# Routed rows only: the mixture of experts of a four-stage transformer block, moved behind the two rounds

## The chip, the cores and the metric

The kernel runs on one core of a Trainium2 chip. The metric is the device time of one launch in microseconds (us); lower is better. A core has a tensor engine (TensorE, PE in the rows, with its weight loads as PEld), a vector engine (VectorE, DVE), a scalar engine (ScalarE, ACT), a general engine (GpSimd, POOL) and a queue engine that mostly issues transfers (SyncE, SP). They run their own instruction lists and meet only at semaphores.

## The reference, cut to what matters

The input is x, 4 batches of 512 tokens of 128 features, all float32. Four blocks are added to x one after the other: cross attention, a two-layer local-attention transformer, an autocorrelation attention, and a causal-attention block with a mixture of experts. Only the last part is touched:

```python
gate_logits = nx2 @ gate_W                       # 128 -> 8 experts
topk_vals, topk_idx = top_k(gate_logits, 2)
dense_gates = one_hot(topk_idx, 8) weighted by softmax(topk_vals)
for e in range(8):                               # every expert on every token
    h = gelu(nx2 @ fc1_w[e].T + fc1_b[e])        # 128 -> 512
    y = h @ fc2_w[e].T + fc2_b[e]                # 512 -> 128
    moe_out += y * dense_gates[..., e:e + 1]     # 0 for six experts of eight
x = x + moe_out
```

There are 2048 tokens, each with two experts of non-zero gate: 4096 (token, expert) pairs carry weight out of 16384.

## The kernel before, in words

A hardware loop (`nc.Fori`) makes two rounds of the same instructions. Each round takes two batches, called streams, and takes them through stages A to D. On each engine the function `alternate` lays out the instructions of the two streams in turns: one step of stream 0, one step of stream 1, as the `yield` statements cut them. Nothing is decided at run time; this written order and the semaphores set all timing. `Ring` hands out banks of the accumulator memory (PSUM) and the semaphores that say full and free; `Marks` are counting semaphores of a stream.

At the end of stage D, with `nT` the normalized tokens turned to features by tokens, the steps are "D gate" (logits), "D peak" (VectorE finds the two best experts of each token; `lrep` holds a 1 for each chosen expert), "D up", "D g", "D b2" (gates turned, and gates times the second biases), and eight steps ("D e", e). For each expert TensorE makes 4 products of 128x512 (`up`, through `product`, line 428) into the two S banks; ScalarE adds the bias, applies Gelu and writes `hid` (line 1002); TensorE makes 4 x 4 products of 128x128 from it (`tokens`, line 438); VectorE multiplies by the gate and adds to y (line 1392), and last adds y to x (line 1397). So a (stream, expert) pair costs 4 wide and 16 narrow products, whatever the routing. Expert weights come in 512 KB transfers on SP's queue into four slots of `place[0]`. SP then stores x, waits until it has landed, and all engines meet at a barrier; GpSimd clears the round's semaphores; a second barrier ends the round.

A float32 product appears in the trace as two MATMUL records and two LDWEIGHTS records, a float32 transpose as one of each.

Of the kernel before, what the change touches and what calls it, by code (L numbers as in the profile page):

```python
# [1 line left out]

# [4 lines left out]
F32 = mybir.dt.float32  # L7
ACT = mybir.ActivationFunctionType
# [15 lines left out]
EXPERT_SLOTS = 4  # L24
# [19 lines left out]
       ("dwo", P), ("dbo", P), ("gate", EXPERTS), ("fc2b", P), ("fc1b", EXPERTS * FC)])  # L44
CONSTS = [("ident", P), ("nident", P), ("headmask", HEADS), ("ind", HEADS), ("nind", HEADS), ("local", 2 * P),
          ("causal", P), ("pick", 2), ("rot", TILES * 2 * 2 * LHD), ("dft", TILES * SEQ), ("idft", TILES * SEQ)]
# [17 lines left out]
PLACES = [max(LAYER_COLS, 2 * TILES * SEQ, EXPERT_SLOTS * 2 * FFN), max(LAYER_COLS, WTOTAL - WCOL["ln1w"][0])]  # L64
# [71 lines left out]
class Stream:  # L136


    def __init__(self, index, sem, sb, psum):
# [15 lines left out]
        region = sb("region" + s, [P, REGION])  # L155
# [56 lines left out]
        self.hid = region[:, 0:2 * FC * SEQ].rearrange("p (a c n) -> p a c n", a=2, c=FC)  # L212
# [38 lines left out]
        def marks(name, keys):  # L251
            return Marks(sem, name + s, keys)
# [26 lines left out]
        self.finished = marks("finished", ["D"])  # L279
        self.mask_scaled = marks("mask_scaled", ["A"])  # L280
# [11 lines left out]
def program(nc, x_dram, ctxT_dram, mask_dram, weights_dram, experts_dram, consts_dram, out_dram, last_stage="D"):  # L292
    with ExitStack() as stack:
# [33 lines left out]
        experts = place[0][:, 0:EXPERT_SLOTS * 2 * FFN].rearrange("p (s n) -> p s n", s=EXPERT_SLOTS)  # L327
        rot_base = c("rot").rearrange("p (t q a d) -> p t q a d", t=TILES, q=2, a=2)
        rot = [sb("rot", [P, TILES, 2, 2, LHD])[:], rot_base]
        streams = [Stream(i, sem, sb, psum) for i in range(STREAMS)]  # L330
# [5 lines left out]
        expert_in = [sem(f"expert_in{i}") for i in range(EXPERT_SLOTS)]  # L336
# [9 lines left out]
        consts_in = sem("consts_in")  # L346

# [22 lines left out]
        with nc.Block() as block:  # L370
# [7 lines left out]
            def _(dve):  # L378
# [15 lines left out]
                v.tensor_copy(causal16[:], c("causal"))  # L394


        with nc.Fori(0, BATCH // STREAMS) as round_no:
            with nc.Block() as block:
                @block.tensor
                def _(pe):  # L400
# [55 lines left out]
                    def stream_program(st):  # L456
# [315 lines left out]

                        def up(e):
                            pe.wait_ge(expert_in[e % EXPERT_SLOTS], 16 * (e // EXPERT_SLOTS + 1))
                            for n in range(FC):
                                product(st, ("D f1", e, n), [(experts[:, e % EXPERT_SLOTS, n * P:(n + 1) * P], nT[:])], ring=S)

                        up(0)
                        yield "D up"
# [6 lines left out]
                        for e in range(EXPERTS):  # L786
                            if e + 1 < EXPERTS:
                                up(e + 1)
                            for n in range(FC):
                                pe.wait_ge(*S.emptied(("D f1", e, n)))  # L790
                            fc2 = experts[:, e % EXPERT_SLOTS, FFN:].rearrange("p (c d) -> p c d", c=FC)
                            tokens(st, ("D f2", e), lambda t: [(st.hid[:, e % 2, n, t * P:(t + 1) * P], fc2[:, n, :])
                                                               for n in range(FC)])
                            yield ("D e", e)
# [4 lines left out]
                def _(act):  # L799
                    def stream_program(st):  # L800
# [195 lines left out]
                        fc1b = w("fc1b").rearrange("p (e c) -> p e c", e=EXPERTS)  # L996

                        def hidden(e):
                            for n in range(FC):
                                key = ("D f1", e, n)  # L1000
                                act.wait_ge(*S.filled(key))
                                nc.scalar.activation(st.hid[:, e % 2, n, :], S.bank(key), ACT.Gelu, bias=fc1b[:, e, n:n + 1]  # L1002
                                                     ).then_inc(S.empty(key), 1)

                        hidden(0)
                        yield "D up"
                        yield "D g"
                        nc.scalar.activation(st.gT[:], turned("D g")[0:EXPERTS, :], ACT.Copy).then_inc(T.empty("D g"), 1)
                        yield "D b2"
                        for e in range(EXPERTS):  # L1010
                            if e + 1 < EXPERTS:
                                if e:
                                    act.wait_ge(*M.filled(("D f2", e - 1)))
                                hidden(e + 1)
                            yield ("D e", e)
# [4 lines left out]
                def _(dve):  # L1020
# [9 lines left out]
                    def stream_program(st):  # L1030
# [341 lines left out]
                        link(v.tensor_tensor(lrep[:, :, 0:8], lrep[:, :, 0:8], logit[:, :, 0:8], ALU.not_equal))  # L1372
                        yield "D peak"
                        dve.wait_ge(*st.selection_exps.done("D"))
# [5 lines left out]
                        yield "D up"  # L1380
# [4 lines left out]
                        dve.wait_ge(*st.selection.done("D"))  # L1385
                        for e in range(EXPERTS):
                            key = ("D f2", e)
                            if e:
                                dve.wait_ge(*M.emptied(("D f2", e - 1)))
                            src = made(key)  # L1390
                            for t in range(TILES):
                                last = v.scalar_tensor_tensor(out=y[:, t], in0=src[:, t * P:(t + 1) * P], scalar=st.gates[:, t, e:e + 1],  # L1392
                                                              in1=y[:, t], op0=ALU.mult, op1=ALU.add)
                            last.then_inc(M.empty(key), 1)
                            yield ("D e", e)
                        dve.wait_ge(*M.emptied(("D f2", EXPERTS - 1)))
                        v.tensor_tensor(x[:], x[:], y[:], ALU.add).then_inc(st.finished.sem, 1)

# [3 lines left out]
                def _(pool):  # L1402
# [26 lines left out]
                    def stream_program(st):  # L1429
# [128 lines left out]
                        for name in ("n2", "gate", "peak", "up", "g", "b2"):  # L1558
                            yield "D " + name
                        for e in range(EXPERTS):  # L1560
                            yield ("D e", e)
# [4 lines left out]
                def _(sp):  # L1566
# [37 lines left out]
                    if last_stage == "D":  # L1604

                        for st in streams:
                            sp.wait_ge(*st.M.filled(("B w2", 1)))
                            sp.wait_ge(*st.biased.done(("B", 1)))
                        a = WCOL["ln1w"][0]
                        sp.dma_start(place[1][:, 0:WTOTAL - a], weights_dram[:, a:]).then_inc(causal_in, 16)  # L1610

                        for st in streams:
                            sp.wait_ge(*st.M.filled("C out"))

                        for e in range(EXPERTS):
                            if e >= EXPERT_SLOTS:
                                for st in streams:
                                    sp.wait_ge(*st.M.filled(("D f2", e - EXPERT_SLOTS)))
                            sp.dma_start(experts[:, e % EXPERT_SLOTS, :], experts_dram[e]).then_inc(expert_in[e % EXPERT_SLOTS], 16)
                    for st in streams:  # L1620
# [9 lines left out]
                        sp.dma_start(batches(out_dram, st)[bass.ds(round_no, 1), :, :].rearrange("o (t p) d -> p (o t) d", p=P),  # L1630
# [159 lines left out]
```

## Time and profile before

| | |
|---|---|
| median of 3 runs | 1436.32 us (1434.22 to 1447.89) |
| the profiled execution | 1437.38 us |
| its span, first to last instruction | 1435.8 us |
| mean granted TensorE clock | 0.911 of 2.4 GHz |
| busy: PE, DVE, ACT, POOL | 1175.1, 746.0, 561.3, 337.7 us |
| transfers | 35.78 MB, mean 25 GB/s |

Busy time is the sum of the instructions' own durations on an engine. It says nothing of which engine another one waits for. Stages have different limits, so a stage is read by itself: the trace can be asked for the busy time of each engine between two moments, for groups of instructions by line, and for the instructions in order of time.

### The profile page before, as it was taken

What the parts mean: (1) busy time and instruction counts of PE and PEld (TensorE: products, weight loads), DVE (VectorE), ACT (ScalarE), POOL (GpSimd) and SP (SyncE); (2) the same over time, 40 slices, a digit from 0 to 9 for tenths busy, and PEclk for the clock granted to TensorE, in tenths of its full rate; (3) what the DMA queues carried; (4) which work ended last, traced back from release to release, by engine and by line L of the source; (5) the groups of instructions that cost most, each with busy time, mean ns of one, the idle gap of its engine ahead of it and who ended that gap; (6) DMA issues with size and microseconds to landing.
All of it is one profiled execution on the core that took longest, in us unless ns stands there. A gap on an engine that the chain in (4) does not pass through costs nothing. (4 is left out here: it accounts for less than half of the span.)

```text
span 1435.8 us, 22667 instructions
## 1 busy us (share of the span) xinstructions
PE 1175.1 (82%) x8504; PEld 729.1 (51%) x8504; DVE 746.0 (52%) x2220; ACT 561.3 (39%) x1416; POOL 337.7 (24%) x440
## 2 busy tenths in 40 slices
PE   5877877787886889899858778778788868898997
PEld 3553564465534333566635535645565433345666
DVE  6877835863436932411267787348534369323112
ACT  2644653554111046333236346445631110463332
POOL 4016503621302024000040174135213020240000
PEclk9998999998887989899969989998988868998999
DMA  5001101100001000000040011021000010000100
GB/s 180 2 2 30 24 1 68 29 16 1 18 0 59 1 1 1 1 30 30 15 156 2 1 30 24 1 74 31 9 1 18 5 55 1 1 2 0 30 30 15
DMA packets 15823, 35.78 MB, mean 25 GB/s; under 512 B 4192, under 2 KB 8288, under 8 KB 14944
## 3 DMA queue, kind: packets, MB, share of 16 engines
q1 hardware_dynamic: 15712, 34.29, 7.6%
q8 instruction: 70, 1.15, 0.3%
q14 instruction: 41, 0.34, 0.1%
HBM read 25.78 MB, written 1.05 MB: 19 GB/s over the span
## 5 line engine op out<-in xcount | busy, mean ns | idle before, releaser
L428 PE MATMUL ps<-normal,place 128*128 128x512 f32 x384 | 193.6, 643 | 0.0
L438 PEld LDWEIGHTS ps<-place,region 128*128 128x128 f32 x1472 | 169.7, 192 | 15.8 <-issue 14.4
L438 PE MATMUL ps<-place,region 128*128 128x128 f32 x1472 | 170.5, 275 | 0.0
L428 PE MATMUL ps<-place,hT 128*128 128x512 f32 x224 | 123.9, 680 | 28.5 <-DVE normal L1161 26.7
L1002 ACT ACTIVATE region<-ps,place 128x512 f32<-128x512 f32 x128 | 88.0, 687 | 128.6 <-PE ps L428 125.9
L1392 DVE SCALAR_TENSOR_TENSOR y<-ps,gates,y 128x128 f32<-128x128 f32 x128 | 36.0, 344 | 183.1 <-PE ps L438 183.1
L428 PEld LDWEIGHTS ps<-normal,place 128*128 128x128 f32 x384 | 72.1, 206 | 93.2 <-issue 50.0
L1434 POOL TENSOR_SCALAR small<-mv 128x4 f32<-128x4 f32 x32 | 7.4, 230 | 469.2 <-DVE mv L1040 469.2
L1481 POOL TENSOR_TENSOR rn<-rn,mhalf 128x8 f32<-128x8 f32 x64 | 112.4, 1756 | 5.3
L831 ACT ACTIVATE probs<-probs,nm 128x77 f32<-128x77 f32 x256 | 88.5, 347 | 61.4 <-DVE nm L1132 61.1
L419 PE MATMUL ps<-cs,probs 128*77 128x128 f32 (+1 forms) x512 | 78.9, 290 | 31.7 <-ACT probs L859 20.2
L1328 DVE TENSOR_REDUCE region<-ps 128x2 f32<-128x768 f32 (+3 forms) x88 | 91.9, 1119 | 13.1 <-PE ps L704 13.1
L419 PEld LDWEIGHTS ps<-cs,probs 128*77 128x77 f32 (+1 forms) x512 | 64.7, 154 | 57.9 <-ACT probs L859 24.7
L428 PEld LDWEIGHTS ps<-place,hT 128*128 128x128 f32 x224 | 42.4, 212 | 81.2 <-DVE normal L1161 47.0
L980 ACT ACTIVATE probs<-ps 128x1024 f32<-128x1024 f32 (+3 forms) x44 | 28.4, 705 | 140.5 <-PE ps L727 140.5
L419 PE MATMUL ps<-cs,normal 128*128 128x128 f32 x112 | 28.0, 398 | 59.2 <-DVE normal L1045 22.5
L859 ACT ACTIVATE probs<-ps,nm 128x128 f32<-128x128 f32 x256 | 73.4, 413 | 5.0 <-DVE nm L1181 5.0
L727 PE MATMUL ps<-region 32*128 32x128 f32 (+3 forms) x512 | 72.3, 500 | 3.3 <-DVE region L1330 2.8
L1340 DVE COPY region<-ps 64x512 f32<-64x512 f32 x32 | 22.0, 689 | 94.1 <-PE ps L740 93.6
L704 PE MATMUL ps<-region 32*128 32x128 f32 (+3 forms) x512 | 59.8, 546 | 0.0
L853 ACT ACTIVATE region<-ps 128x512 f32<-128x512 f32 x64 | 38.5, 601 | 53.6 <-PE ps L428 53.4
L1550 POOL TENSOR_SCALAR_AFFINE_SELECT probs<-probs 128x256 f32<-128x256 f32 x44 | 17.7, 408 | 163.4 <-ACT probs L980 162.4
(215 smaller groups left out, 2077.2 us busy)
## 6 DMA issues: line engine op xcount, KB each, us to landing
place<-experts_in SPq DMA_DIRECT2D x16, 512.0 KB, 3.9
region<-region SPq DMA_DIRECT2D x56, 130.0 KB, 2.3
place<-weights SPq DMA_DIRECT2D x4, 1668.0 KB, 11.4
place<-constants SPq DMA_DIRECT2D x2, 2048.0 KB, 7.6
wt<-weights SPq DMA_DIRECT2D x2, 640.0 KB, 6.1
place<-weights SPq DMA_DIRECT2D x2, 600.0 KB, 3.8
x<-x_in SPq DMA_DIRECT2D x4, 256.0 KB, 3.6
cs<-constants SPq DMA_DIRECT2D x2, 512.0 KB, 5.1
```

The source lines that it names most:

```text
L419: last = nc.tensor.transpose(bank[0:cols, i * at:i * at + rows], source(i), ident[0:rows, 0:rows])
L428: last = nc.tensor.matmul(bank[0:rows, 0:cols], lhsT, rhs, start=(i == 0), stop=(i == len(terms) - 1))
L438: last = nc.tensor.matmul(bank[:, t * cols:(t + 1) * cols], lhsT, rhs, start=(i == 0), stop=(i == len(pairs) - 1))
L704: last = nc.tensor.matmul(banks[:, b, j * wide:(j + 1) * wide], st.qD[rows(s), g // 2, t * P:wide], st.kD[rows(s), g, 0:wide], start=False ...
L727: last = nc.tensor.matmul(banks[:, b, k * P:SEQ], st.kD[rows(s), g, k * P:(k + 1) * P], st.qD[rows(s), g // 2, k * P:SEQ], start=True, sto ...
L831: last = nc.scalar.activation(row, row, ACT.Exp, bias=st.nm[:, i % 2, n:n + 1], accum_out=st.sums_of[:, t % 2, 4 * g + n:4 * g + n + 1])
L853: nc.scalar.activation(st.sq[:, j, :], st.Q.bank(key), ACT.Square).then_inc(st.squares.sem, 1)
L859: last = nc.scalar.activation(st.probs[:, e, n * P:(n + 1) * P], st.R.bank(key)[:, n * P:(n + 1) * P], ACT.Exp, bias=st.nm[:, e, n:n + 1])
L1002: nc.scalar.activation(st.hid[:, e % 2, n, :], S.bank(key), ACT.Gelu, bias=fc1b[:, e, n:n + 1]).then_inc(S.empty(key), 1)
L1328: v.tensor_reduce(out, src, X_AXIS, ALU.max, negate=True).then_inc(st.K.empty(key), 1)
L1392: last = v.scalar_tensor_tensor(out=y[:, t], in0=src[:, t * P:(t + 1) * P], scalar=st.gates[:, t, e:e + 1], in1=y[:, t], op0=ALU.mult, op1 ...
L1481: g.tensor_tensor(rn, rn, mhalf[:, 0:8], ALU.pow).then_inc(st.norms.sem, 1)
```

## The change

Inside a round the experts are not computed. In a new step "D rank" TensorE multiplies the chosen-expert flags with a triangular and an all-ones matrix, which gives each token its place in the list of its expert. VectorE works out, for each token, the two row numbers in a table `rows` in device memory (`slots`) and the two gates, in some 18 small instructions per stream. GpSimd copies the normalized tokens twice into `st.rows` (130 wide: 128 features, gate, target row) and issues 8 indirect transfers per stream that scatter them to `rows`, 128 rows each. With the second stream it waits for all 16, and advances the token numbers. SP loads all eight first matrices (2 MB, `up`) and all eight second matrices (2.1 MB, `down`) in one transfer each. x, with "D b2" added, goes to a buffer `part` in place of the output. At the end of a round GpSimd also executes `dma_reset` on one semaphore.

Behind the two rounds stands a new block, `expert_blocks`, written out for 39 blocks of 128 table rows. 39 is the most that 4096 pairs in 8 lists can fill; spare blocks run on unused rows. Each block does: SP reads the table row of the block's start into a register (`value_load`) and loads 128 rows; TensorE transposes them; VectorE reads the expert number into a register, copies that expert's first matrix (128x512) into one of two buffers, and applies the norm's weight and bias; TensorE makes 4 products of 128x128; ScalarE four Gelus of 128x128; TensorE reads the expert number into a register and makes 4 accumulating products straight out of `down`; VectorE multiplies by the gate; GpSimd reads the expert number too, copies 4 bias columns and the 128 target numbers, and scatters the 128 result rows with an indirect transfer into `routed`. At last `part` and the two halves of `routed` are loaded, added and stored in four quarters.

```diff
 inside a round, step "D rank" (VectorE; every link() waits for the instruction itself)
+    link(v.tensor_copy(st.offs[:, 0, :], taken[:]))
+    for t in range(TILES - 1):
+        link(v.tensor_tensor(st.offs[:, t + 1, :], totals[:, t, :], st.offs[:, t, :], ALU.add))
+    v.tensor_tensor(taken[:], totals[:, TILES - 1, :], st.offs[:, TILES - 1, :], ALU.add)
+    v.tensor_tensor(st.slot_of, ranks, st.offs, ALU.add).then_inc(M.empty("D rank"), 1)
...
+    v.tensor_reduce(st.rows[:, :, :, P], st.mine, X_AXIS, ALU.add).then_inc(st.row_gates.sem, 1)
 inside a round (GpSimd)
+    for i in range(TOP):
+        g.tensor_copy(st.rows[:, i, :, 0:P], st.ntok)
...
+    pool.wait_ge(*st.row_gates.done("D"))
+    for t in range(TILES):
+        for i in range(TOP):
+            g.indirect_dma_start(rows_dram, bass.IndirectOffsetOnAxis(st.slots[:, i, t:t + 1], 0), st.rows[:, i, t, :], None,
+                                 bounds_check=SPARE - 1, oob_is_err=False).then_inc(scattered, 16)
+    if st.index == STREAMS - 1:
+        pool.wait_ge(scattered, 16 * STREAMS * TOP * TILES)
 behind the rounds (SyncE)
+    sp.wait_ge(pads_ready, 1)
+    for e in range(EXPERTS):
+        row = nc.sync.value_load(numbers[0:1, e:e + 1], min_val=0, max_val=SPARE - P)
+        sp.dma_start(rows_dram[bass.ds(row, P), :], nothing[:]).then_inc(padded, 16)
...
+    for b in range(BLOCKS):
+        row = nc.sync.value_load(starts[0:1, b:b + 1], min_val=0, max_val=SPARE)
+        if b >= AHEAD:                                  # AHEAD = 6
+            sp.wait_ge(rows_turned, b - AHEAD + 1)
+            sp.wait_ge(results_ready, b - AHEAD + 1)
+            sp.wait_ge(targets_ready, b - AHEAD + 1)
+        sp.dma_start(rows[:, b % AHEAD, :], rows_dram[bass.ds(row, P), :]).then_inc(rows_in[b % AHEAD], 16)
 (TensorE)
+    for i in range(BLOCKS + 3):
+        if i < BLOCKS:
+            pe.wait_ge(rows_in[i % AHEAD], 16 * (i // AHEAD + 1))
...
+            nc.tensor.transpose(turned[i % 2][:, 0:P], rows[:, i % AHEAD, 0:P], ident).then_inc(rows_turned, 1)
+        b = i - 2       # first products, 4 of 128x128, wait for inputs_ready, up_ready, hidden_ready of b - 2
...
+        b = i - 3
+            e = nc.tensor.value_load(experts[0:1, b:b + 1], min_val=0, max_val=EXPERTS - 1)
+            pe.wait_ge(hidden_ready, b + 1)
...
+            for n in range(FC):
+                last = nc.tensor.matmul(made[b % 2][:, 0:P], hid[:, b % 2, n * P:(n + 1) * P],
+                                        down[:, bass.ds(e, 1), n * P:(n + 1) * P].rearrange("p a d -> p (a d)"),
+                                        start=(n == 0), stop=(n == FC - 1))
 (VectorE)
+    for i in range(BLOCKS + 4):
+        e = nc.vector.value_load(experts[0:1, i:i + 1], min_val=0, max_val=EXPERTS - 1)
+        if i >= 2:
+            dve.wait_ge(hidden_made, i - 1)
+        v.tensor_copy(w1[:, i % 2, :], up[:, bass.ds(e, 1), :].rearrange("p a n -> p (a n)")).then_inc(up_ready, 1)
+        dve.wait_ge(rows_turned, i + 1)
+        v.tensor_scalar(xT[:, i % 2, :], turned[i % 2][:, 0:P], w("ln2w"), w("ln2b"), ALU.mult, ALU.add).then_inc(inputs_ready, 1)
+        b = i - 4
+        dve.wait_ge(results_made, b + 1)
...
+        v.tensor_scalar(result[:, b % 3, :], made[b % 2][:, 0:P], rows[:, b % AHEAD, P:P + 1], None, ALU.mult
 (GpSimd)
+    for i in range(BLOCKS + 4):
+        e = nc.gpsimd.value_load(experts[0:1, i:i + 1], min_val=0, max_val=EXPERTS - 1)
...
+        g.tensor_copy(bias[:, i % 3, :], down[:, bass.ds(e, 1), FFN:DOWN].rearrange("p a n -> p (a n)")).then_inc(down_ready, 1)
...
+        g.tensor_copy(targets[:, i % AHEAD:i % AHEAD + 1], rows[:, i % AHEAD, P + 1:ROW]).then_inc(targets_ready, 1)
+        b = i - 4
+        pool.wait_ge(results_ready, b + 1)
...
+        g.indirect_dma_start(routed_dram, bass.IndirectOffsetOnAxis(targets[:, b % AHEAD:b % AHEAD + 1], 0), result[:, b % 3, :], None,
```

## Rows read from the trace of the kernel before

**Rows 1.** The page, part 1: busy us, share of the span, instructions

```profile
PE 1175.1 (82%) x8504; PEld 729.1 (51%) x8504; DVE 746.0 (52%) x2220; ACT 561.3 (39%) x1416; POOL 337.7 (24%) x440
```

**Rows 2.** The page, part 4: the chain that ended last, by line

```profile
PE ps L428 12%; PE ps L438 7%; PE ps L419 3%; DVE region L1328 2%; PE ps L727 2%; ACT probs L859 2%; POOL rn L1481 2%; PE ps L740 1%; PE ps L573 1%; DVE probs L1127 1%; PE ps L539 1%; PE ps L704 1%; DVE normal L1045 1%; DVE probsT L1119 1%; ACT region L879 0%
```

**Rows 3.** Busy time by stretch: length, engines with counts, clock, transfers

```profile
591.00:715.00 124.00, 121.27 (x666) 83.00 (x665) 23.94 (x96) 46.44 (x68) 0.00 (x0) 0.98 0.05 18
...
1306.00:1431.00 125.00, 122.15 (x666) 83.23 (x665) 23.99 (x96) 46.44 (x68) 0.00 (x0) 0.98 0.06 18
573.00:591.00 18.00, 11.77 (x80) 11.00 (x80) 11.18 (x57) 2.98 (x5) 2.53 (x4) 0.84 0.00 1
```

**Rows 4.** Groups by line and shape, 591 to 715 us: busy us, mean ns

```profile
L428 PE MATMUL ps<-normal,place 128*128 128x512 f32 x128 | 63.3, 624 | 0.0
L438 PE MATMUL ps<-place,region 128*128 128x128 f32 x512 | 59.4, 275 | 0.0
```

**Rows 5.** Timeline inside the experts: start us, length us, instructions

```profile
603.81 3.89 PE L428 MATMUL ps<-normal,place 128*128 128x512 f32 x8
...
607.53 3.73 PE L438 MATMUL ps<-place,region 128*128 128x128 f32 x32
...
611.10 3.79 PE L428 MATMUL ps<-normal,place 128*128 128x512 f32 x8
```

**Rows 6.** Timeline: float32 transposes of stage D

```profile
573.57 3.69 PE L754 MATMUL ps<-cs,region 128*128 128x128 f32 x32 [1.42 <-issue]
```

**Rows 7.** Timeline: choice of experts ready, ends of both rounds, the next load

```profile
593.13 0.19 DVE L1372 TENSOR_TENSOR lrep<-lrep,logit 128x32 f32<-128x32 f32 x1
593.35 0.19 DVE L1375 TENSOR_TENSOR gex<-gex,lrep 128x32 f32<-128x32 f32 x1
...
713.79 1.28 DVE L1397 TENSOR_TENSOR x<-x,y 128x512 f32<-128x512 f32 x2
714.50 0.99 SPq L1630 DMA_DIRECT2D x_result<-x  x2
720.35 0.41 SPq L1583 DMA_DIRECT2D x<-x_in  x1
...
1429.67 1.28 DVE L1397 TENSOR_TENSOR x<-x,y 128x512 f32<-128x512 f32 x2
```

**Rows 8.** Groups by line and shape, VectorE: busy us, mean ns

```profile
L1348 DVE TENSOR_TENSOR normal<-ps,rsumD 128x128 f32<-128x128 f32 x16 | 4.7, 292 | 0.5
L1280 DVE TENSOR_SCALAR ew<-ew,top 16x512 f32<-16x512 f32 x4 | 1.9, 474 | 0.1
```

**Rows 9.** Timeline, ScalarE: three activations of 128x128 in a row

```profile
291.28 0.88 ACT L859 ACTIVATE probs<-ps,nm 128x128 f32<-128x128 f32 x3
```

**Rows 10.** Groups by line and shape, GpSimd: busy us, mean ns

```profile
L1481 POOL TENSOR_TENSOR rn<-rn,mhalf 128x8 f32<-128x8 f32 x64 | 112.4, 1756 | 5.3
L1434 POOL TENSOR_SCALAR small<-mv 128x4 f32<-128x4 f32 x32 | 7.4, 230 | 469.2 <-DVE mv L1040 469.2
L1420 POOL TENSOR_TENSOR cs<-cs,wt 128x256 f32<-128x256 f32 x4 | 2.9, 734 | 0.2
```

**Rows 11.** Timelines of VectorE and of GpSimd at one moment

```profile
732.13 1.58 DVE L1094 TENSOR_TENSOR region<-region,cs 128x1232 f32<-128x1232 f32 x1
...
732.49 1.81 POOL L1420 TENSOR_TENSOR rot<-cs,wt 128x256 f32<-128x256 f32 x1
```

**Rows 12.** Transfers by issue: count, KB each, median us to landing

```profile
region<-region SPq DMA_DIRECT2D x56, 130.0 KB, 2.3
...
place<-constants SPq DMA_DIRECT2D x2, 2048.0 KB, 7.6
...
x_result<-x SPq DMA_DIRECT2D x4, 256.0 KB, 2.5
...
ctxT<-ctxT_in SPq DMA_DIRECT2D x4, 38.5 KB, 3.3
```

More of the change, by code:

```diff
@@ L210, in __init__ @@
         self.top = sb("top" + s, [HEADS, 24])
-        self.hid = region[:, 0:2 * FC * SEQ].rearrange("p (a c n) -> p a c n", a=2, c=FC)
+        self.rows = part(0, TOP, TILES, ROW)
+        at = TOP * TILES * ROW
+        self.offs = part(at, TILES, EXPERTS)
+        self.slot_of = part(at + 32, TILES, EXPERTS)
+        self.mine = part(at + 64, TOP, TILES, EXPERTS)
+        self.ends = part(at + 128, TOP, TILES)
+        self.slots = stack.enter_context(nc.sbuf_tensor("slots" + s, [P, TOP, TILES], U32))
         self.logit = sb("logit" + s, [P, TILES, 16])
@@ L771, in stream_program @@
                         yield "D peak"
[L773 to L779, printed above, removed]
+                        pe.wait_ge(*st.chosen.done("D"))
+                        reuse(M)
+                        bank = M.take("D rank")
+                        chosen = st.lrep[:, :, 0:EXPERTS]
+                        n = TILES * EXPERTS
+                        for i, name in enumerate(("earlier", "ones")):
+                            last = nc.tensor.matmul(bank[:, i * n:(i + 1) * n].rearrange("p (t e) -> p t e", t=TILES), c(name), chosen,
+                                                    start=True, stop=True)
+                        last.then_inc(M.fill("D rank"), 1)
+                        yield "D rank"
                         pe.wait_ge(*st.selection.done("D"))
@@ L785, in stream_program @@
                         yield "D b2"
[L786 to L794, printed above, removed]
+                        yield "D rows"
                     alternate("pe", stream_program)
@@ L995, in stream_program @@
                         yield "D peak"
[L996 to L1006, printed above, removed]
+                        yield "D rank"
+                        nc.scalar.activation(st.gT[:], turned("D g")[0:EXPERTS, :], ACT.Copy).then_inc(T.empty("D g"), 1)
                         yield "D g"
[L1008 removed]
                         yield "D b2"
[L1010 to L1015, printed above, removed]
+                        yield "D rows"
                     alternate("act", stream_program)
@@ L1384, in stream_program @@
                         dve.wait_ge(*M.emptied("D b2"))
[L1385 to L1396, printed above, removed]
                         v.tensor_tensor(x[:], x[:], y[:], ALU.add).then_inc(st.finished.sem, 1)
+                        yield "D rows"
                     alternate("dve", stream_program)
@@ L1613, in _ @@
                             sp.wait_ge(*st.M.filled("C out"))
[L1615 to L1619, printed above, removed]
+                        sp.dma_start(up, up_dram.rearrange("p (e n) -> p e n", e=EXPERTS)).then_inc(up_in, 16)
+                        sp.wait_ge(*streams[0].M.filled("D wo"))
+                        sp.dma_start(down, down_dram.rearrange("p (e n) -> p e n", e=EXPERTS)).then_inc(down_in, 16)
                     for st in streams:
@@ L1637, in program @@
             assert [s.num for s in batch_sems] == list(range(first, first + n))
+            nc.gpsimd.dma_reset(range(scattered.num, scattered.num + 1))
             nc.gpsimd.sem_clear(range(first, first + n))
             nc.all_engine_barrier()
+        if last_stage == "D":
+            with nc.Block() as block:
+                expert_blocks(block)
 def constants():
@@ L1666, in constants, with same @@
     put("pick", (r // HD == a) | (r == 16 + a))
+    put("earlier", part[:, None] < part[None, :])
+    put("ones", np.ones((P, P)))
+    def same(v):
+        return np.broadcast_to(np.asarray(v, np.float32).reshape(1, -1), (P, np.size(v)))
+    put("first_slot", same(np.arange(EXPERTS) * SLOTS + 1))
+    put("block_no", same(np.arange(BLOCKS)))
+    put("block_at", same(np.arange(TOKENS // P) * P))
+    put("upto", same(np.tril(np.ones((EXPERTS, EXPERTS)))))
+    put("token", part[:, None] + P * np.arange(TILES)[None, :])
+    put("nowhere", TOP * TOKENS + part)
     half = np.arange(0, LHD, 2, dtype=np.float32)
```

223 lines of the change are left out of this document (200 added, 23 removed).

## The prediction

> **What bounds the kernel now.** The page first: TensorE is busy 82% of the span [rows 1], and the two costliest lines of the chain that ended last are its wide and narrow products, 12% and 7% [rows 2]. That is a mean over stages, so I asked for the busy time by stretch. From the choice of experts to the last addition, 591 to 715 us, TensorE is busy 121.3 of 124 us at a granted clock of 0.98; the second round's stretch reads the same; GpSimd does nothing there, VectorE 24 us [rows 3]. The groups name the work: 128 records of 512 columns, 512 of 128 [rows 4]. The timeline gives the beat: the wide products of one (stream, expert) pair start at 603.81, those of the next at 611.10, with 3.73 us for 32 narrow records between [rows 5]. So the experts are bound by TensorE, 7.2 us a pair, 16 pairs a round. What takes work off TensorE there shortens the kernel, until something else sets the beat.
>
> **What is removed.** The chosen experts stand at 593.3, the last addition of the round ends at 713.79 + 1.28 = 715.07, the store is issued about 0.5 and lands 2.5 later: 718.1 [rows 7, 12]. The second round's stretch is 1 us longer [rows 3, 7].
>
> **What a round gets.** VectorE's chain of some 18 small linked instructions costs 0.22 us each (593.13 to 593.35 [rows 7]): 3.8 us per stream. The first stream's slots stand at 597.1, the second's near 601. TensorE's two small products and the second-bias step lie beside it. GpSimd's copies of the tokens (4 of 512 columns, about 1 us each after 1.47 for 256 columns doubled from 0.73 [rows 10]) fall into a stretch where it is busy 2.5 of 18 us [rows 3]: nothing; without that cover, 4 us a round. The loads of both matrices, 2 MB at 7.6 us each [rows 12], are issued by SP long before, and only the store of x stands behind them: nothing. Then come 16 indirect transfers on GpSimd, one after the other. No row shows one. Below stands SP's issue, hardware-made, 0.5 us [rows 7]; above, GpSimd's dearest instruction, 1.76 us [rows 10]. As GpSimd has 128 addresses to write, I take 1.2, about the middle. 597.1 + 16 x 1.2 = 616.3, landing 2.5: 618.8, and 0.7 for the token addition and the reset: 619.5. Saved: 98.5 in the first round, 99.4 in the second, together 198 us.
>
> **The blocks behind the rounds.** Each engine has a beat of its own, and the longest counts.
>
> *Register loads.* TensorE, VectorE, GpSimd and SP each load one per block, and the engine's list stands still behind it. No row shows one. Below: nothing. Above: the shortest transfer there and back, 2.3 us [rows 12]. It is a read of one word by the sequencer, nearest to an issue of 0.5 [rows 7]; with the arithmetic for the address I take 0.8. The Trainium skill (DMA: Bandwidth & Descriptors, Latency and other measured facts) gives a `tensor_load` floor of about 0.6 us; by it every beat would be 0.2 shorter and the total some 10 us lower.
>
> *TensorE.* A narrow record takes 3.73 / 32 = 0.117 [rows 5], a transpose 3.69 / 32 = 0.115 [rows 6]: 16 x 0.117 + 0.115 = 1.98 us at full clock. In the stretch before the experts, where TensorE is busy 65%, the clock was 0.84, in the experts 0.98 [rows 3]; I take 0.9, so 2.2 us. With the register load 0.8, behind which the fourth step waits, and 0.2 for waits: **3.2 us**.
>
> *GpSimd.* Register 0.8, two small copies 0.46 [rows 10], scatter 1.2, waits 0.3: 2.8.
>
> *VectorE.* Register 0.8, the matrix copy 0.47, two instructions of 128 columns 0.29 each [rows 8], waits 0.3: 2.2. *ScalarE.* Three activations take 0.88, four 1.12 [rows 9].
>
> *The row buffers.* SP reloads a buffer when the result of block b - 6 has been made, which is in step b - 2; so two beats must hold: products and hand-over 1.3, VectorE's copy, norm and result 1.05, hand-over 0.2, a transfer of 65 KB, between 2.3 and 3.3, say 2.8 [rows 12]. 5.4 / 2 = 2.7; at 3.3 it would be 2.9. Not the longest, but near.
>
> So the loop runs at TensorE's 3.2 us: 40 x 3.2 = 128, and 3 for the two short first steps: 131.
>
> *Ahead of the loop.* SP fills eight pads: (0.8 + 0.55) x 8 = 11 us, with VectorE's 15-odd small instructions beside it; whole load and landing 3; first register load and row transfer 3.6: 18 us. *Behind it.* Result, scatter and landing, 4 us. The merge reads 2 MB (7.6), with eight issues of 0.5 partly beside it, adds the last quarter (about 1.3), stores it (2.5) and reaches the end; with latencies, 15 us.
>
> **The sum.** Against the profiled execution's own 1437.4 us (span 1435.8; the rest lies around it; the median is 1436.3, 1 us lower): 1437.4 - 198 + 18 + 131 + 4 + 15 = **1407 us**, 2% faster. TensorE's own work on the experts falls from 2 x 115 us to 39 x 2 = 77, but most of the gain is given back: to registers, scatters, fill and drain. Of the remaining 29 us the beat decides: 40 steps, so a beat of 3.9 breaks even and each 0.1 costs 4 us.
>
> **The rivals.**
>
> *The registers are dear (slower).* A load costs TensorE what a transfer takes, 2.3. For: the list of an in-order engine can't go on without the value, and the matrix is chosen by it. Against: it moves one word, where the 2.3 is for 128 partitions. Its beat is 2.2 + 2.3 + 0.2 = 4.7, 60 us more; the pads cost 12 more: 1479. It decides from a load of 1.5 us, where the beat reaches 3.9.
>
> *TensorE runs at its lower clock (slower).* The blocks are strings of short products with gaps; at 1.2 GHz the 1.98 becomes 3.96, the beat 5.0: 1407 + 72 = 1479. For: the clock of 0.84 at 65% busy says that part of that stretch was at 1.2 GHz. Against: no working stage stayed low [rows 3], and at the lower clock the engine would be busy 80% of the beat, near what the experts show at 0.98.
>
> *GpSimd sets the beat (about the same).* Each scatter costs 1.76 as its power instruction does, and VectorE's copy holds it up. For: the 256-column product on GpSimd took 1.81 us beside a VectorE instruction that reads two tiles of SBUF, which ran until 733.71, against 0.73 elsewhere [rows 10, 11]: 1.1 us of waiting. 0.8 + 0.46 + 1.76 + 0.3 + 0.47 = 3.8, 24 us more; the rounds 2 x 16 x 0.56 = 18 more: 1449. By the Trainium skill (SBUF, on the trap "DVE blocks DMA") a float32 copy by VectorE from SBUF to SBUF locks GpSimd out while it writes descriptors; by that rule, with which the rows of GpSimd's wait agree as far as locking goes, the copy's 0.47 is the least that a scatter under it loses, and the time is this rival's.
>
> *Registers and scatters are cheap (much faster).* Both at 0.5 or so: the row buffers set the beat at 2.8, 16 less; rounds 2 x 16 x 0.5 = 16 less, less yet at the pads: 1373 to 1380. For: both are small requests. Against: four engines read registers in every block.
>
> *It doesn't save what it says.* 39 blocks always run, filled or not: 4992 rows for 16384, so the work falls by 3.3 whatever the routing. I give this nothing of its own.
>
> **How the numbers follow.** Forecast 0.38, dear registers 0.15, low clock 0.12, GpSimd 0.15, cheap 0.15, something within a per cent between them 0.05. About 1% is what this measurement can tell from no change, so faster means below 1422: 0.38 + 0.15 = 0.53. Within 1%: GpSimd's and the rest, 0.20. Slower: 0.27. The predicted time is the forecast's, 1407. For the range: 1376 takes in nearly all of the cheap case, and 1468 takes in GpSimd's and the gentler half of the two slow ones, which leaves 0.2 out. The forecast's own range is 1390 to 1422 (beats of 2.8 to 3.5).
>
> **What would show it.** In the changed kernel's trace: 16 GpSimd transfers spaced 1.2 us at each round's end, the rounds' pause reached about 98 us earlier; then 39 starts of a transpose spaced 3.2 us, TensorE idle by "issue" about 0.8 in each, clock near 0.9. If GpSimd sets the beat, VectorE and SP wait on it for results or for buffers, and TensorE waits for rows; if SP does, rows arrive last at the transpose. If the starts stand 4.7 apart with a long "issue" gap at the fourth step, the registers are dear. I am wrong outright if the beat exceeds 3.9, or if the fixed pieces (18, 4, 15) are together over 60 us.

## The result, and the profile after

The changed kernel takes 1372.57 us in the median of 4 runs (1368.13 to 1374.07), the kernel before 1436.26 beside it: 64 us or 4.4% less by these medians; the ratio of the runs is 0.953 (0.949 to 0.958). The forecast was 1407 with a range from 1376 to 1468; the direction was right, the size was not, and the time lies 3 us below the range.

The page, part 1, and the part of part 6 with the rows' transfers (count, KB each, median us to landing):

```profile
PE 1030.8 (75%) x7903; PEld 653.1 (48%) x7903; DVE 771.4 (56%) x2293; ACT 516.5 (38%) x1443; POOL 428.2 (31%) x607
...
region<-rows SPq DMA_DIRECT2D x39, 65.0 KB, 1.8
```

TensorE lost 144 us of work against [rows 1], and of that 64 reached the total. The timeline around the end of the first round and the start of the blocks (start, length, engine, line, idle before and what ended it) says where the rest of the round's time stands:

```profile
586.42 1.11 DVE L1235 TENSOR_SCALAR normal<-y,mv,rstd 128x128 f32<-128x128 f32 x4 [0.31 <-POOL rstd L1635]
587.76 1.71 DVE L1235 TENSOR_SCALAR normal<-y,mv,rstd 128x128 f32<-128x128 f32 x4 [0.23 <-POOL rstd L1635]
...
592.18 0.19 DVE L1550 COPY logit<-ps 128x32 f32<-128x32 f32 x1 [2.72 <-PE ps L649]
...
600.38 1.25 POOL L1768 DMA_INDIRECT rows<-region,slots  x1 [9.14 <-issue]
601.93 0.98 POOL L1768 DMA_INDIRECT rows<-region,slots  x1 [0.30 <-issue]
...
620.25 0.97 POOL L1768 DMA_INDIRECT rows<-region,slots  x1 [0.30 <-issue]
622.63 0.22 POOL L1772 TENSOR_SCALAR token<-token 128x4 f32<-128x4 f32 x1 [1.40 <-DMA rows<-region,slots]
626.73 0.40 SPq L1795 DMA_DIRECT2D x<-x_in  x1
...
1244.06 0.35 SPq L464 DMA_DIRECT2D rows<-nothing  x1
...
1249.58 0.43 DVE L570 COPY region<-place 128x512 f32 x1 [1.05 <-issue]
...
1253.51 0.43 SPq L469 DMA_DIRECT2D region<-part  x1
1255.74 5.86 SPq L478 DMA_DIRECT2D region<-rows  x6
...
1259.39 0.66 PE L499 MATMUL ps<-cs,region 128*128 128x128 f32 x2 [36.69 <-DMA region<-rows]
```

The 16 scatters are an unbroken chain on GpSimd, most of them 0.97 us busy and 0.30 of issue. The first load of the second round, which stood at 720.35 [rows 7], stands at 626.73. The last piece of the block's timeline:

```profile
1352.05 1.15 PE L517 MATMUL ps<-region 128*128 x8 [0.44 <-ACT region L530]
...
1354.37 0.97 POOL L605 DMA_INDIRECT routed<-region,targets  x1 [0.41 <-issue]
1356.54 3.65 SPq L484 DMA_DIRECT2D region<-routed  x8
```

So the profiled execution (span 1369.6, its own time 1371.3) divides like this; the blocks begin at 1244.1, which is 191.7 before the old span's end at 1435.8:

| | forecast | trace |
|---|---|---|
| saved in the two rounds | 198 | 191.7 |
| block start to first transpose | 18 | 15.3 |
| first transpose to last scatter | 131 | 95.0 |
| last scatter to the merge's first load | 4 | 2.2 |
| merge | 15 | 13.1 |
| total | 1407 | 1371.3 |

The forecast counted its 131 to TensorE's last product, which ends at 1353.20; divided there, the two middle rows of the trace read 93.8 and 3.3.

Busy time by stretch: length, then PE, PEld, DVE, ACT, POOL with counts, granted clock, share of the DMA engines, GB/s.

```profile
591.00:640.00 49.00, 15.00 (x62) 11.72 (x61) 18.82 (x99) 4.56 (x8) 22.61 (x25) 0.50 0.32 105
...
1265.00:1345.00 80.00, 70.95 (x580) 66.81 (x579) 34.98 (x102) 38.74 (x137) 43.41 (x99) 1.00 0.20 52
```

Inside the blocks TensorE is busy 71 of 80 us, at its full 2.4 GHz: a clock of 1.00, where 0.9 was taken. VectorE and GpSimd are about half free. What the missing 9 us are, the line of the 39 transposes and the engines' waits between 1265 and 1345 us tell (us in total, times, longest):

```profile
L499 PEld LDWEIGHTS ps<-cs,region x39: 137/141/230, 1259.4 to 1345.8; 128*128 128x128 f32 x39
...
PEld ps L499 <- DMA region<-rows: 12.2, 17, 1.5
...
PE ps L499 <- DMA region<-rows: 8.1, 13, 1.3
...
PE ps L499 <- ACT region L530: 0.9, 3, 0.3
```

From 1259.4 to 1345.8 are 38 beats of **2.27 us** (forecast: 3.2). TensorE's waits for rows make 8.1 of the 9 us, and they stand in about every second beat: 17 waits of the weight loads, 13 of the products. (The expectation of the first experiment below speaks of 58 us over 33 steps; that adds up the two instruction lists, PE and PEld, and holds the 36.7 us before the loop.) One pair of beats:

```profile
1322.85 0.33 PE L499 MATMUL ps<-cs,region 128*128 128x128 f32 x1 [1.16 <-DMA region<-rows]
...
1323.02 1.06 PE L507 MATMUL ps<-region 128*128 128x128 f32 x8
...
1323.92 1.15 PE L517 MATMUL ps<-region 128*128 x8
...
1324.22 0.43 DVE L570 COPY region<-place 128x512 f32 x1 [2.28 <-PE ps L507]
...
1324.89 0.34 DVE L578 TENSOR_SCALAR region<-ps,region 128x128 f32<-128x128 f32 x1
...
1327.18 0.33 PE L499 MATMUL ps<-cs,region 128*128 128x128 f32 x1 [0.21 <-DMA region<-rows]
```

Step i's transposes start at 1322.85; VectorE copies a matrix when step i's first products have ended, and makes a result only as third instruction after them (1324.89 to 1325.23); only then may SP reload a buffer, and the transpose of step i + 2 starts at 1327.18, when that load has landed. SP's own waits in 1265 to 1345 us say the same (us in total, times, longest):

```profile
SPq L477 <- DVE region L578: 44.1, 31, 5.6
```

The cycle spans two beats, and one wait in a pair is enough to fill it up. And the register load, from the sequencer's records (ns, lowest/median/highest):

```profile
L512 PEldq TENSOR_LOAD <-experts x39: 295/307/495, 1261.7 to 1350.7; - x39
L512 PEldq FUSED_REGOPS  x39: 151/151/165, 1262.2 to 1351.0; - x39
L512 PEldq SEQ_ASSERT  x39: 18/18/28, 1262.4 to 1351.2; - x39
```

It exists, and from the start of its first record to the end of its last are 0.59 us in the median of the 39 (0.58 to 0.71), not far from the 0.8 taken; but TensorE's second products, which stand behind it, have hardly any "issue" idle time in front of them in all 80 us (0.2 us, once). So the theory after the result, **A**: the loop runs at the pace of the row buffers, and TensorE's sequencer loads the register while the array still works on products queued ahead of it. The rival **B** is the prediction's: the load stands in TensorE's path, and something else was over-estimated.

### The profile page after: what moved, and what is told of

Same layout as the page of the kernel before. It is cut to its first block and busy times, and to the rows that moved or that the text cites. A ratio compares the mean times of both kernels' runs of the same rounds, so it can differ in the third digit from the quotient of the medians.

```text
span 1369.6 us, 22837 instructions
## 1 busy us (share of the span) xinstructions
PE 1030.8 (75%) x7903; PEld 653.1 (48%) x7903; DVE 771.4 (56%) x2293; ACT 516.5 (38%) x1443; POOL 428.2 (31%) x607
## 5 line engine op out<-in xcount | busy, mean ns | idle before, releaser
L639 PE MATMUL ps<-normal,place 128*128 128x512 f32 x128 | 67.9, 689 | 0.0
L530 ACT ACTIVATE region<-ps,region 128x128 f32<-128x128 f32 x156 | 44.6, 369 | 56.2 <-PE ps L507 54.3
L1371 DVE TENSOR_REDUCE nm<-ps 128x4 f32<-128x512 f32 x64 | 41.2, 685 | 28.9 <-PE ps L750 28.9
L1309 DVE COPY probsT<-ps 77x512 f32<-77x512 f32 x64 | 43.3, 676 | 23.0 <-PE ps L630 22.8
L1680 POOL TENSOR_SCALAR rn<-ss 128x8 f32<-128x8 f32 x64 | 18.5, 289 | 112.2 <-DVE ss L1343 112.2
L1343 DVE TENSOR_REDUCE ss<-region 128x8 f32<-128x512 f32 x64 | 43.5, 680 | 17.6 <-ACT region L1058 17.1
```

Source lines behind the costliest of these rows:

```text
L530: last = nc.scalar.activation(hid[:, b % 2, n * P:(n + 1) * P], hidden[b % 2][:, n * P:(n + 1) * P], ACT.Gelu, bias=bias[:, b % 3, n:n + 1])
L639: last = nc.tensor.matmul(bank[0:rows, 0:cols], lhsT, rhs, start=(i == 0), stop=(i == len(terms) - 1))
L1309: v.tensor_copy(st.probsT[0:CTX, u % 2, :], made(key, T)[0:CTX, :]).then_inc(T.empty(key), 1)
L1343: v.tensor_reduce(st.ss[:, i % 2, 8 * j:8 * j + 8], st.sq[:, j].rearrange("p (h d) -> p h d", d=LHD), X_AXIS, ALU.add).then_inc(st.sums.se ...
L1371: v.tensor_reduce(nm[:, e, :], scores, X_AXIS, ALU.max, negate=True).then_inc(st.maxima.sem, 1)
```

## Experiments

Medians below; the runs of one group shared a chip and its runs of the kernel before. Beats are the first to the last transpose, divided by the beats between.

**More row buffers.** Theory A says that eight buffers in place of six free the loop.

```diff
-AHEAD = 6
+AHEAD = 8
```

> Eight row buffers in place of six (AHEAD 8); nothing else differs. Theory A (the cycle of the row buffers sets the beat: a transfer is issued only when the result two beats earlier has been made, and takes 1.8 us or more to land): the chain then has four beats for it, TensorE's waits for rows (58 us over 33 steps in the changed kernel) vanish, and the beat falls from 2.27 us to the next engine's, about 2.0 to 2.1: 6 to 10 us off the 1372.6, so 1363 to 1367. Rival B (the register load in front of TensorE's fourth step sets the beat): no change, 1372.

1351.80 us (1351.17 to 1352.25), ratio 0.943 (0.941 to 0.944). The beat is 1.84 us, and once the loop has filled, TensorE is never idle:

```profile
1260.00:1320.00 60.00, 59.88 (x537) 59.77 (x536) 31.50 (x94) 36.14 (x128) 39.41 (x92) 1.00 0.24 65
```

The weight loads, too, are busy 59.77 of the 60 us, so that the register load, which is still there, leaves no gap before the second products. The buffers were the bound, and what comes next is TensorE's own work: a steady beat of 1.89 us (eight records 0.89, eight 0.89, a transpose 0.107). The 1363 to 1367 expected was too high: no other engine held the beat at 2.0 to 2.1.

**The same cycle broken elsewhere.** Six buffers as before, but VectorE makes block i - 4's result at the top of its step, ahead of the matrix copy, so that the buffer comes free about a microsecond earlier.

```diff
 (VectorE) for i in range(BLOCKS + 4):
+    b = i - 4
+    ...  wait for results_made, make the result, signal results_ready
     if i < BLOCKS:
         e = nc.vector.value_load(...)
         v.tensor_copy(w1[...], up[...])
         v.tensor_scalar(xT[...], turned[...], ...)
-    b = i - 4
-    ...
```

> VectorE's instruction that makes the result of block b - 4 stands first in its step, ahead of the matrix copy and of the norm, with six row buffers as in the changed kernel. In the changed kernel it stands behind the copy, which waits for TensorE's first products of the same step; SP's row transfer waits for the result. Theory A (the row buffers' cycle): the result comes about 1.2 us earlier in a step, the two beats hold the transfer, and the beat falls to TensorE's own 1.89 us (seen with eight buffers) or a little over: 12 to 15 us off 1372.6, so 1357 to 1361. Rival C (eight buffers helped by something else than the time of the reload, say the spread of the buffers over memory): no change, 1372.

1354.17 us (1351.92 to 1360.77), ratio 0.941 (0.937 to 0.944), beat 1.84. The waits for rows are the start-up alone:

```profile
  DMA region<-rows: 37.2, 2
```

This is 3 us under the 1357 to 1361 expected. Two different edits that touch the same cycle give the same gain, and this one leaves the buffers where they were. The cycle is the cause.

**No register load on TensorE.** Every block takes expert 0's second matrices, at a fixed address; the products' number and shapes stay.

```diff
-    e = nc.tensor.value_load(experts[0:1, b:b + 1], ...)
-    down[:, bass.ds(e, 1), n * P:(n + 1) * P]...
+    down[:, 0, n * P:(n + 1) * P]
```

> TensorE reads the second matrix of expert 0 in every block, at a fixed address, with no register load (the other experts' second matrices are left out of the computation). Theory A (the load lies on TensorE's sequencer while the engine still works through products that were handed to it): less than 2 us change, 1371 to 1373. Rival B (my prediction: the engine stands still behind the load, 0.7 to 0.8 us in each of 39 blocks): 27 to 31 us less, about 1343. A part of that, 8 us or so, would speak for an engine that stands still for a part of the load.

1369.64 us (1365.68 to 1374.63), ratio 0.955 (0.952 to 0.957), beat 2.33 (changed kernel 2.27). Nothing is gained: B falls. As the rows hold the beat here, this run by itself shows that the load is not the bound; that it costs nothing even where TensorE is the bound, the run with eight buffers shows.

**Two and four loads per block**, used by the products in turn, with six buffers; then two with eight.

```diff
-    e = nc.tensor.value_load(...)
+    e = [nc.tensor.value_load(...) for n in range(2)]      # or range(FC)
-    down[:, bass.ds(e, 1), ...]
+    down[:, bass.ds(e[n // 2], 1), ...]                    # or e[n]
```

> Two register loads of the same expert number per block on TensorE in place of one; products 1 and 2 use the first, 3 and 4 the second. Theory A: sequencer time per block 2 x 0.7 us for loads plus the dispatch of some 34 instructions still fits, or nearly, into the beat of 2.27 us: 0 to 8 us more, 1373 to 1381. Rival B (every load stops the engine): 0.7 x 39 = 27 us more, 1400.

1374.57 us (1373.47 to 1375.29), ratio 0.958; beat 2.37.

> Four register loads per block on TensorE, one for each product. Theory A: 4 x 0.7 = 2.8 us of sequencer time per block and the dispatch of the other instructions can't be hidden any more; the beat becomes the sequencer's, 3.0 to 3.6 us, so 28 to 50 us more than 1372.6: 1400 to 1423. Rival B (every load stops the engine on top of its own work): three more loads of 0.7 on a beat of 2.27, 4.4 us, 82 us more: 1455. With e5_two this gives the price of a load once its cover is gone.

1418.48 us (1415.90 to 1421.04), ratio 0.989 (0.987 to 0.991). TensorE's weight loads, which run ahead of the products, now stop in front of the second products:

```profile
1302.59 0.97 PEld L517 LDWEIGHTS ps<-region 128*128 128x128 f32 x8 [1.53 <-issue]
...
1306.17 0.97 PEld L517 LDWEIGHTS ps<-region 128*128 128x128 f32 x8 [1.62 <-issue]
```

3.58 us from one to the next: here is the picture which the prediction had described for one load.

> Two register loads per block on TensorE with eight row buffers, where TensorE's own products fill the beat of 1.89 us without a gap. Theory A (the sequencer runs ahead of the engine and a load is free as long as the products handed to the engine last; four loads gave a beat of 3.59, so the cover is about 4 x 0.75 - 1.7 = 1.3 us): 1.5 - 1.3 = 0.2 us a beat, 8 us more than 1351.8, 1360. Rival B (a second load costs its 0.75 us each time): 29 us more, 1381. Rival E (a load costs the engine nothing at all up to three): 1352.

1365.66 us (1364.42 to 1375.16), ratio 0.951 (0.946 to 0.955), 14 more than with one load and eight buffers, and

```profile
1291.86 0.97 PEld L517 LDWEIGHTS ps<-region 128*128 128x128 f32 x8 [0.24 <-issue]
...
1294.07 0.97 PEld L517 LDWEIGHTS ps<-region 128*128 128x128 f32 x8 [0.24 <-issue]
```

2.21 us from one to the next. Over all beats from the sixth transpose on the means are 1.90 us with one load, 2.26 with two (both with eight buffers) and 3.57 with four: two loads cost 0.36 more, four 1.68. A straight line through these two gives 0.66 us a load, less a cover of just under 1 us: the first load fits under the products queued ahead, the second only in part. The expectation of 1360 had the cover too large, at 1.3. With six buffers the second load cost 2 us in all by the medians (6 against the repeat below), not 14, because the rows had held the beat above 2.2 already; in that trace TensorE's idle time is mostly the load's:

```profile
PE ps L517 <- issue: 6.6, 22, 0.5
...
PE ps L499 <- DMA region<-rows: 1.7, 4, 0.7
```

**More blocks.** 58 in place of 39; the further 19 run on unused rows.

```diff
-BLOCKS = 39
+BLOCKS = 58
```

> 58 blocks in place of 39; the 19 more run on spare rows, and their 128 result rows have target numbers out of bounds, which the transfer leaves out. It prices a beat by itself, apart from fill, drain, pads and merge. Theory A: 19 x 2.27 = 43 us more than 1372.6, 1416, or some us less if spare blocks' transfers are short. My prediction's beat: 19 x 3.2 = 61 more, 1433.

1411.33 us (1406.89 to 1414.67), ratio 0.980 (0.976 to 0.985). Against the changed kernel that is 2.04 us per further block by the medians; the traced beat is 2.22. Both lie far from 3.2, so the fixed pieces don't hide an error of the beat.

**The second matrix copied too.** VectorE copies it, one block at a time into four buffers, and TensorE reads it there; no register on TensorE.

```diff
+    v.tensor_copy(w2[:, i % 4, :], down[:, bass.ds(e, 1), 0:FFN]...).then_inc(second_ready, 1)
-    down[:, bass.ds(e, 1), n * P:(n + 1) * P]...
+    w2[:, b % 4, n * P:(n + 1) * P],
```

> The second matrix is copied per block too, by VectorE (128x512, into four buffers, right behind the first matrix's copy), and TensorE reads the copy at a fixed address with no register. Theory A: the copy's 0.43 us lies in the cycle of the row buffers, in front of the norm and the result, so two beats grow by 0.43 to 0.5, one by 0.22 to 0.25: 9 to 10 us more, 1381 to 1383. Rival B (the register load on TensorE costs 0.7 per block): 27 us less for its removal and 9 more, 1354. Rival D (VectorE isn't on the path): 1372.

1374.43 us (1370.41 to 1377.08), ratio 0.954 (0.949 to 0.958): no difference from the changed kernel that can be told. In the trace its beat is 2.41, 0.14 and 0.22 above the two traces of the changed kernel (2.27 here, 2.19 in the repeat below); behind the first wait TensorE idles 15 us for rows where it was 8, still in about every second beat. The trace points the way that was expected (the copy stands inside the rows' cycle), but the 9 to 10 us expected didn't come. Reading in place is worth a few microseconds at most here; that these would be for VectorE's sake and not the register's is argued, not shown.

**The changed kernel again**, unaltered, on the chip of the run with two loads and eight buffers and of the last one below.

> The changed kernel unaltered, beside the next two on one chip: 1372.6 us as before, 1368 to 1375.

1368.62 us (1364.19 to 1371.63), ratio 0.952 (0.948 to 0.956), with a traced beat of 2.19. So beats from 2.19 to 2.33 are one and the same here, and so are totals within some 4 us on different chips.

**A better version.** Eight buffers, four of the eight pads issued from ScalarE's queue, and the load of `part` behind the first eight row loads.

```diff
-AHEAD = 6
+AHEAD = 8
 (SyncE)
-    for e in range(EXPERTS):                # pads
+    for e in range(0, EXPERTS, 2):
...
-    sp.dma_start(whole, ...)                # ahead of the row loads
+    if b == AHEAD:
+        sp.dma_start(whole, ...)
 (ScalarE)
+    act.wait_ge(pads_ready, 1)
+    for e in range(1, EXPERTS, 2):
+        row = nc.scalar.value_load(...)
+        nc.scalar.dma_start(rows_dram[bass.ds(row, P), :], nothing[:]).then_inc(padded, 16)
```

> Eight row buffers (1351.8 us by themselves), and ahead of the loop half of the eight pad transfers goes out on ScalarE's queue, each with its register load, and the load of the summed tokens is issued behind the first eight row loads. Theory: pads take 1.0 us each one after the other, four fewer in SP's list save 4 us, the load of the tokens another 0.5; 4 to 5 us less than 1351.8: 1347 to 1348. Rival: the pads' landing or the issue on ScalarE takes the time back: 1351.

1347.57 us (1346.29 to 1348.76), ratio 0.935 (0.932 to 0.938): the best, below both kernels.

```profile
1240.71 0.35 SPq L464 DMA_DIRECT2D rows<-nothing  x1
...
1241.86 3.51 ACTq L528 DMA_DIRECT2D rows<-nothing  x4
...
1242.13 3.78 SPq L468 DMA_DIRECT2D rows<-nothing  x4
...
1248.39 5.89 SPq L479 DMA_DIRECT2D region<-rows  x6
...
1250.37 0.45 PE L500 MATMUL ps<-cs,region 128*128 128x128 f32 x1 [30.97 <-DMA region<-rows]
```

9.7 us from the block's start to its first transpose, for 15.3: the pads take half the time on each of two queues, and the first row load lands in less than 2 us, which behind the load of `part` took 3.5.

**The merge's loads on two queues**, on top of it.

```diff
-    for dst, first in ((low, 0), (high, TOKENS)):  sp.dma_start(dst[:, part], ...)
+    sp.dma_start(low[:, part], ...)                 # SyncE
+    nc.scalar.dma_start(high[:, part], ...)         # ScalarE
```

> As e7_best, and in the merge the second half of the routed rows is loaded from ScalarE's queue in place of SP's, four issues each instead of eight in one list. Theory: the eight issues take 0.47 us each one after the other, and the last addition follows the last landing; with four in a list the last one is issued 1.9 us earlier, so 1 to 2 us less than 1347.6: about 1346. Rival: the 2 MB take their 6 us whoever issues them: no change.

1348.77 us (1346.07 to 1358.71), ratio 0.940 (0.935 to 0.945): no gain that can be told, though a spread of 12 us could hide the 1 to 2 expected. The traces tell more: the eight issues take 1.8 us in place of 3.65, but from the merge's first load to the end are 13.3 us and 13.5 without the change. The eight issues were not what the merge waits for.

## Why the prediction was wrong

*What bounds the kernel, and what is removed.* Held: what came away was TensorE's work on the experts, and the stretch of the new blocks is again TensorE's, busy 71 of 80 us.

*The rounds: 191.7 in place of 198.* The chain to the slots was sized well: 595.68 to 599.35 is 3.7 us (3.8). GpSimd begins its first scatter 1.0 us after the rows' gates stand. From the first scatter's start to the last one's end are 20.8 us (19.2), as a plain one takes 1.28 with its issue and two take longer; the last then lands in 1.4 (2.5). From there to the next load are 4.1 us, where the forecast had 0.7 and, as in the old kernel, 2.3. One cost the prediction had set to nothing: the second stream's four instructions of L1235 take 1.71 us where the first's take 1.11, and 1.11 for both in the kernel before; GpSimd copies the tokens beside them. Together these are some 3 us a round.

The logits stand at 592.18, 2.6 us later than the old kernel's 589.61: the 0.6 just named, and 2.0 that are there before stage D's transposes. Those 2.0 are no cost of the change. Twelve traces hold the same rounds (the changed kernel's and all variants'), and the first transposes stand anywhere from 571.00 to 575.55, on both sides of the old 573.57 [rows 6]. The kernel before, the changed kernel, and two lines of its repeat:

```profile
589.61 0.19 DVE L1360 COPY logit<-ps 128x32 f32<-128x32 f32 x1 [2.71 <-PE ps L438]
```

```profile
575.55 3.69 PE L965 MATMUL ps<-cs,region 128*128 128x128 f32 x32 [1.44 <-issue]
```

```profile
571.24 3.68 PE L965 MATMUL ps<-cs,region 128*128 128x128 f32 x32 [1.45 <-issue]
...
1239.71 0.35 SPq L464 DMA_DIRECT2D rows<-nothing  x1
```

So the blocks begin at 1239.71 in the repeat, and from 1239.43 to 1244.06 over the twelve. Against the one trace of the kernel before, the rounds saved 192 to 196 us, and the trace divided above is the latest of them.

*The beat, the step that failed.* "TensorE ... with the register load 0.8, behind which the fourth step waits" had nearly the right size (0.6) in the wrong place. The list of instructions does stand still behind the load; the array doesn't, as long as it has products queued. The run without the load gained nothing, one load with eight buffers leaves TensorE busy 59.88 of 60 us, and only two and four loads show on the beat. With that, TensorE's real term was 1.89 us: 1.98 with the durations of [rows 5, 6] at full clock, and the 0.2 for a clock of 0.9 found nothing in the trace, where the granted clock was 1.00 from 1265 us on, nor did the 0.2 for waits beside the register load. These three items stand for 1.2 us of the 3.2; over 40 beats that is 49 us, more than the whole error of 34.

*The row buffers.* The prediction worked out this cycle and called it "not the longest, but near". It was the longest. In the pair of beats shown above it is 4.33 us: 1.37 from the transposes to VectorE's copy (1.3), 1.01 for copy, norm and result (1.05), then 1.95 for SP's turn and the transfer (0.2 + 2.8). So the cycle was right in every instruction, and only the transfer was off: 65 KB landed in 1.8 us in the median, where the nearest rows had 2.3 to 3.3 for other sizes and shapes [rows 12]. With 1.8 the same sum gives 4.35 / 2 = 2.2, near the beat that was measured (2.27, and 2.19 in the repeat); with the 2.8 it gave 2.7. The lesson of both: where two terms stand near each other, the forecast needs to look at what is left if the longer one is hidden, and the "cheap" rival, which did so, should have had more than 0.15.

*The fixed pieces.* 15.3, 3.3 and 13.1 us for 18, 4 and 15: each a little high, 5 us together, which by luck about makes up for the rounds' miss of 6 in this trace.

*The rivals.* *Dear registers* fell: 0.3 us for the load proper, 0.6 in all. *The lower clock* fell: it was at 0.50 (1.2 GHz throughout) from 591 to 640 us, where TensorE was busy 15 of 49; and still at 0.52 from 1259.4 to 1265 us, the loop's first 5.6 us after 15 in which TensorE did nothing; from 1265 on it was 1.00. *GpSimd* did not set the beat; it is busy 43 of 80 us, and SP waited for it twice, 2.0 us in all. *Cheap* named the right bound and nearly the right time (1373 to 1380), but not by its own road: scatters and registers cost what the forecast had, and the gain came from hiding the one and from a fast transfer. *It doesn't save what it says* fell.

*The two pages of the Trainium skill.* The prediction cited the Trainium skill (DMA: Bandwidth & Descriptors, Latency and other measured facts) for a `tensor_load` floor of about 0.6 us. The records here show 0.31 us for TENSOR_LOAD and 0.15 for the arithmetic on the address, 0.59 with the gaps, so the page's figure fits the whole and not the load alone; neither would have moved the total. It also cited the Trainium skill (SBUF — State Buffer, the trap "DVE blocks DMA"), by which a copy on VectorE holds up a scatter. Here that depends on which of the two starts first:

```profile
1297.27 0.43 DVE L570 COPY region<-place 128x512 f32 x1 [0.99 <-PE ps L507]
1297.37 1.18 POOL L605 DMA_INDIRECT routed<-region,targets  x1 [2.45 <-issue]
...
1320.72 0.97 POOL L605 DMA_INDIRECT routed<-region,targets  x1 [1.18 <-DVE region L578]
...
1320.94 0.43 DVE L570 COPY region<-place 128x512 f32 x1 [1.00 <-PE ps L507]
...
1328.56 0.69 DVE L570 COPY region<-place 128x512 f32 x1 [1.32 <-PE ps L507]
1328.98 0.29 POOL L596 COPY region<-region 128x4 f32 x1
```

The copy of 1320.94 begins 0.22 us after a scatter and lies wholly under it, and both take what they take alone. In 27 of the changed kernel's 39 blocks the copy begins under a scatter, and these scatters take 0.975 us in the median. Where the copy has begun first, the scatter takes longer, as the page has it: 1.18 us at 1297.37, the one such case in the changed kernel. In the run with VectorE's result first it happened in 22 blocks, and 19 of these scatters took 1.03 to 1.30:

```profile
1264.23 0.43 DVE L577 COPY region<-place 128x512 f32 x1 [0.76 <-PE ps L507]
1264.30 1.30 POOL L605 DMA_INDIRECT routed<-region,targets  x1 [0.63 <-issue]
```

That is the most a scatter lost, 0.33 us, with 0.36 of the copy still to run. The prediction had the copy's whole 0.47 as the least. It didn't matter for the time, as the loop waited for GpSimd in neither run. At 1328.56 the copy meets GpSimd's own small copy, and VectorE's goes from 0.43 to 0.69, GpSimd's from 0.21 to 0.29.

## What to carry to other kernels

Before a sequencer's instruction (a register load, address arithmetic) is put into an engine's beat, ask what that engine has queued ahead of it: as long as this lasts longer than the instruction, it costs nothing, and the next one may cost part of its time or all. For each loop with reused buffers write out the cycle from release to reuse as was done here, but use the transfer's shortest plausible landing time as well as the middle one; if it is near the longest beat, more buffers, or the releasing instruction earlier in its engine's step, is a change of one line worth trying first. When a part of a beat is uncertain, work the total out once with that part hidden, and give this case a chance of its own that is not small.

## What the runs showed of the hardware that I had not expected

- A register load on TensorE is 0.31 us (TENSOR_LOAD), 0.15 (arithmetic) and gaps, 0.59 together; beside 17 narrow records of 1.89 us one is free, two cost 0.36 us a beat, four 1.68.
- With short strings of products of 128x128, TensorE busy 71 of 80 us and 13 waits for rows of up to 1.3 us, the granted clock was 1.00 in all of the 80.
- An indirect transfer of 128 rows cost GpSimd 0.97 us and 0.30 of issue, and followed the one before at 1.28 us.
- 65 KB from device memory at an address from a register landed 1.8 us after the issue (1.7 to 3.5), the longest behind a 1 MB load.
- A VectorE copy and a GpSimd copy between on-chip buffers stretched one another (0.43 to 0.69, 0.21 to 0.29). A scatter that began while a VectorE copy ran took up to 1.30 us for 0.97; a copy that began under a scatter took its 0.43.
- The same two rounds ended up to 4.6 us apart from one trace to the next, most of it there before the first round's stage D; what moves them is open. Not tried: reading the first matrix in place through a register too.
